# An audio tower on eight cores: values in narrow products, the quantiser on VectorE, 2 KB weight rows, new orders, half of the shift subtraction on GpSimd

**Profile.** How to read it: one execution, slowest core, us unless ns; L and a number is a source line. 1 busy time by engine, 2 the same in 40 slices (tenths; PEclk the granted TensorE clock), 3 DMA queues, 4 the chain that set the end, 5 groups by cost and what they waited for, 6 DMA issues and landing times.

```text
span 57.4 us, 1402 instructions; the slowest of 8 cores (54.5 to 57.4 us)
## 1 busy us (share of the span) xinstructions
PE 45.9 (80%) x512; PEld 33.8 (59%) x512; DVE 34.8 (61%) x138; ACT 33.1 (58%) x99; POOL 17.1 (30%) x29
## 2 busy tenths in 40 slices
PE   4985259999999999887999999699999975635610
PEld 1313056997897696757897976477677844303200
DVE  1007240940720348999999799999999252368630
ACT  5300061110379349769997996969157899996000
POOL 6807007007999990400000000000059022050000
PEclk9999955556999999999999999999999999999955
DMA  0697999999920012000210100120000000000422
GB/s 0 120 308 82 252 325 322 331 373 321 315 69 20 0 29 61 1 0 0 73 41 23 46 23 0 44 57 1 0 0 0 0 0 11 0 0 33 150 91 91
DMA packets 4450, 5.19 MB, mean 90 GB/s; under 512 B 571, under 2 KB 2908, under 8 KB 4444
## 3 DMA queue, kind: packets, MB, share of 16 engines
q1 hardware_dynamic: 4444, 5.10, 30.4%
HBM read 4.05 MB, written 0.52 MB: 80 GB/s over the span
## 4 chain that ended last, share of the span: by engine, by line
PE 44%; ACT 20%; DVE 17%; issue 7%; DMA 6%; SPq 1%; DVEq 0%
PE ps L630 8%; PE ps L610 6%; DMA X<-in_x 6%; PE ps L646 6%; PE ps L682 5%; PE ps L655 5%; DVE top L509 5%; ACT k L397 4%; PE ps L695 4%; PE ps L705 4%; ACT qf L442 3%; ACT xiT L447 2%; PE ps L720 2%; ACT q_shift L439 2%; DVE z L541 2%
## 5 line engine op out<-in xcount | busy, mean ns | idle before, releaser
L338 POOL TENSOR_TENSOR h2b<-h,bias_rows 128x256 f32<-128x256 f32 x4 | 3.7, 931 | 23.0 <-DVE h L549 23.0
L509 DVE MAX8 top<-s 128x8 f32<-128x63 f32 x64 | 8.7, 209 | 1.5 <-ACT s L409 1.3
L646 PE MATMUL ps<-hnT,wqk 128*128 128x128 f32 x64 | 8.7, 281 | 0.8 <-ACT v_rows L404 0.6
L646 PEld LDWEIGHTS ps<-hnT,wqk 128*128 128x128 f32 x64 | 7.8, 191 | 1.9 <-ACT v_rows L404 0.8
L630 PE MATMUL ps<-cst,xsT 128*128 128x256 f32 x16 | 6.3, 512 | 1.8 <-issue 1.7
L682 PE MATMUL ps<-cst,z 128*128 128x128 f32 x32 | 6.4, 287 | 0.6 <-DVE z L541 0.5
L276 POOL TENSOR_TENSOR X<-X 128x256 f32<-128x256 f32 x6 | 4.3, 722 | 8.0 <-DMA X<-in_x 8.0
L397 ACT ACTIVATE k<-ps,bk_par,cst 128x128 f32<-128x128 f32 x16 | 6.5, 470 | 0.0
L423 ACT ACTIVATE prT<-ps 128x512 f32<-128x512 f32 x8 | 4.7, 614 | 2.3 <-PE ps L684 2.1
L487 DVE SCALAR_TENSOR_TENSOR h<-ps,cst,pos_bias 128x256 f32<-128x256 f32 x4 | 1.9, 483 | 6.8 <-PE ps L630 6.8
L684 PE MATMUL ps<-minus_big,cut 128*128 128x128 bf16 x32 | 5.8, 219 | 0.0
(11 more groups left out here) (67 smaller groups left out, 77.1 us busy)
## 6 DMA issues: line engine op xcount, KB each, us to landing
X<-in_x SPq DMA_DIRECT2D x8, 256.0 KB, 7.0
wqk<-in_w_qk SPq DMA_DIRECT2D x2, 256.0 KB, 7.3
v<-v_rows SPq DMA_DIRECT2D x16, 32.0 KB, 1.9
out<-y SPq DMA_DIRECT2D x4, 128.0 KB, 1.7
cst<-in_w_front SPq DMA_DIRECT2D x1, 325.0 KB, 5.5
wv<-in_w_v SPq DMA_DIRECT2D x1, 256.0 KB, 8.1
wo<-in_w_out SPq DMA_DIRECT2D x1, 256.0 KB, 7.7
tern_i<-in_w_ffn SPq DMA_DIRECT2D x1, 256.0 KB, 7.6
```

The costliest lines, as they stand in the source:

```text
L509: last = nc.vector.max(out=top8[:, t, i, g, :], in_=s[:, t, i, g, 0:N])
L646: last = nc.tensor.matmul(chunks_in_psum("qk", t, c)[:, o, :], wqk[:, c, ci, o, :], hnT[:, t, ci, :], start=(ci == 0), stop=(ci == CH - 1))
```

**Starting point.**

| what | before |
|---|---|
| median of 3 runs | 59.01 us (58.97 to 59.46) |
| the profiled execution | 59.21 us, span 57.4 us on its slowest core |
| spans of the 8 cores | 54.5 to 57.4 us |
| PE busy | 45.9 us (80%) |
| VectorE (DVE) busy | 34.8 us (61%) |
| ScalarE (ACT) busy | 33.1 us (58%) |
| GpSimd (POOL) busy | 17.1 us (30%) |
| values products, L655, 128x256 | 16 instructions, 4.4 us, mean 398 ns |
| copy of the values, L404, ScalarE | 4, mean 384 ns |

**Task.**

```python
def reference(x, ...):            # x: 64 x 250 x 256
    # 1 tokens: mean of 4 frames (63 tokens of 250 frames), 32 position features beside it
    sums = x.reshape(B, Mb, K, D).sum(axis=2)
    h = jnp.concatenate([sums / counts, fourier(pos)], axis=-1) @ W.T + b
    # 2 attention, 16 heads of 16 channels over 63 tokens; only the 6 largest scores of a row count
    q, k, v = split(layernorm(h) @ w_qkv + b_qkv)
    scores = jnp.einsum('bhnd,bhmd->bhnm', q, k) * 16 ** -0.5
    mask = 1 at the top_k(scores, 6) of each row
    attn = softmax(scores * mask - 1e9 * (1 - mask))
    h = h + jnp.einsum('bhnm,bhmd->bhnd', attn, v).reshape(B, N, C) @ w_out + b_out
    # 3 feed forward: input in 8-bit steps, weights -1, 0, 1
    x_int = clip(round(layernorm(h) / scale), -127, 127)
    return h + (x_int * scale) @ (ternary_weight - 1).T + bias
```

**Change tried.** The values product of a tile is done in eight products of 64 rows and 128 columns, whose results lie such that ScalarE copies them in two activations straight into the block layout; the DMA of the values is gone. The quantiser's steps of all four tiles are VectorE's. Token weights, values weights, output weights and ternary weights are laid out by the host with one row of 2 KB for each partition; the token weights have a transfer of their own, ahead of the constants, and the values weights are loaded after the tokens of tiles 2 and 3. GpSimd subtracts the shift for part 1 of every tile, with a semaphore for each part. All four orders are new, and the numbers of fill products are 22, 18, 4, 6 in place of 6, 28, 4, 8.

The host's layouts, semaphores that only change their names, and index changes of readers are left out of the diff.

```diff
--- before.py
+++ after.py
@@ -31,11 +31,11 @@
 F32_MAX = 3.4028234e38
 
 WARM_UP = (8,)
-FILL = (6, 28, 4, 8)
-
-
-
-C_TOK, C_ID, C_INV, C_EVEN, C_ODD, C_COLS = 0, 4 * P, 5 * P, 5 * P + 1, 5 * P + 2, 5 * P + 3
+FILL = (22, 18, 4, 6)
+
+
+
+C_ID, C_INV, C_EVEN, C_ODD, C_COLS, C_ALL = 0, P, P + 1, P + 2, P + 3, 192
 
 
 PARTS = 2
@@ -58,36 +58,36 @@
 
 ORDERS = {
     "pool": """
-        frames:0 frames:1 frames:2 frames:21 frames:3 frames:31 tern:0 hb:0 hb:1 hb:2 hb:3 h2b:0 h2b:1 h2b:2
-        h2b:3
+        frames:0 frames:1 frames:2 frames:21 frames:3 frames:31 hb:0 hb:1 hb:2 z:01 z:11 z:21 z:31 h2b:0
+        tern:0 h2b:1 hb:3 h2b:2 h2b:3
     """,
     "act": """
-        lsc:0 lv1:0 rs1:0 hnT:0 lv1:1 rs1:1 qk:0 qk:01 hnT:1 v:0 lv1:2 s:0 rs1:2 s:01 qk:1 qk:11 hnT:2 lv1:3
-        etop:0 rs1:3 v:1 s:1 s:11 qk:2 ln:0 hnT:3 qk:21 v:2 etop:1 qk:3 s:2 ln:1 s:21 qk:31 pT:0 pT:01 v:3
-        s:3 s:31 pT:1 etop:2 pT:11 oT:0 ln:2 etop:3 oT:1 ln:3 pT:2 pT:21 pT:3 oT:2 lv2:0 pT:31 rq:0 lv2:1
-        qfa:0 rq:1 oT:3 lv2:2 qfa:1 rq:2 xia:0 qfa:2 xia:1 lv2:3 rq:3 xia:2
+        lv1:0 rs1:0 hnT:0 lv1:1 rs1:1 qk:0 qk:01 hnT:1 s:0 lv1:2 rs1:2 s:01 qk:1 hnT:2 qk:11 etop:0 qk:2
+        lv1:3 s:1 ln:0 s:11 rs1:3 qk:21 v:0 v:1 hnT:3 etop:1 v:2 s:2 ln:1 s:21 qk:3 qk:31 pT:0 pT:01 etop:2
+        s:3 s:31 lsc:0 oT:0 pT:1 ln:2 pT:11 etop:3 oT:1 ln:3 pT:2 pT:21 v:3 lv2:0 rq:0 pT:3 pT:31 oT:2 lv2:1
+        rq:1 oT:3 lv2:2 rq:2 lv2:3 rq:3
     """,
     "dve": """
-        frames:01 pos:0 scl:0 h:0 st1:0 mv1:0 frames:11 hn:0 h:1 st1:1 mv1:1 hn:1 h:2 st1:2 mv1:2 max:0 hn:2
-        h:3 max:01 st1:3 ztop:0 mv1:3 cut:0 hn:3 den:0 max:1 max:11 shift:0 ztop:1 cut:1 z:0 den:1 z:01
-        max:2 shift:1 max:21 z:1 cut:2 z:11 ztop:2 max:3 max:31 den:2 ztop:3 cut:3 shift:2 den:3 z:2 shift:3
-        z:21 h2:0 z:3 h2:1 z:31 st2:0 st2:1 mv2:0 mv2:1 h2:2 st2:2 xi:0 mv2:2 xi:1 h2:3 st2:3 mv2:3 xi:2 y:0
-        qf:3 y:1 xi:3 y:2 xiT:3 y:3
+        frames:01 pos:0 h:0 st1:0 mv1:0 frames:11 hn:0 h:1 st1:1 mv1:1 hn:1 scl:0 h:2 st1:2 mv1:2 hn:2 max:0
+        max:01 ztop:0 h:3 den:0 st1:3 mv1:3 cut:0 max:1 hn:3 max:11 shift:0 ztop:1 z:0 den:1 cut:1 shift:1
+        max:2 z:1 max:21 ztop:2 cut:2 den:2 max:3 max:31 shift:2 ztop:3 z:2 den:3 cut:3 shift:3 h2:0 z:3
+        st2:0 mv2:0 h2:1 qf:0 xi:0 st2:1 mv2:1 xiT:0 qf:1 xi:1 h2:2 st2:2 h2:3 mv2:2 st2:3 mv2:3 xiT:1 qf:2
+        qf:3 xi:2 xi:3 y:0 xiT:2 xiT:3 y:1 y:2 y:3
     """,
     "pe": """
-        warm:0@7 pos:0@0 fill:0@7 tok:0@0<pos:0 tok:01@0 fill:1@7 tok:1@0<tok:0 tok:11@0 fill:2@7 hnT:0@1
-        fill:3@7 qk:0@1 qk:01@0<tok:1 hnT:1@2 tok:2@1<qk:0 v:0@3 tok:21@1 s:0@4 tok:3@1<tok:2 qk:1@3<v:0
-        tok:31@1 qk:11@4<s:0 v:1@1<tok:3 hnT:2@3<qk:1 s:1@4 qk:2@1<v:1 hnT:3@3 qk:21@4<s:1 v:2@1<qk:2 qk:3@3
-        s:2@4 qk:31@1<v:2 pT:0@3<qk:3 pT:01@4<s:2 v:3@1<qk:31 s:3@4<pT:01 pT:1@1<v:3 pT:11@3 pv:0@4<s:3
-        pv:1@3 proj:0@4 proj:1@3 pT:2@1 pT:21@5 pT:3@1<pT:2 pv:2@5 pT:31@1<pT:3 proj:2@5 pv:3@1 xiT:0@5
-        proj:3@1 xiT:1@3 ff:0@1<proj:3 ff:1@3 xiT:2@5 ff:2@5 xiT:3@3 ff:3@3
+        warm:0@4 fill:0@4 tok:0@5 pos:0@3 tok:01@5 fill:1@4 tok:1@6 fill:2@4 tok:11@6 hnT:0@7 fill:3@4
+        qk:0@6<tok:1 qk:01@4 tok:2@0 hnT:1@1 tok:21@0 s:0@3 qk:1@7 qk:11@0<tok:2 hnT:2@4<s:0 tok:3@6
+        tok:31@6 qk:2@7 s:1@0 qk:21@5 v:0@7<qk:2 v:1@6<tok:3 hnT:3@1 v:2@0 s:2@2 qk:3@1 qk:31@6 pT:0@3<s:2
+        pT:01@0 pT:1@1<qk:3 s:3@4 pT:11@3<pT:0 pv:0@0 v:3@5<s:3 proj:0@4 pv:1@0 pT:2@6 pT:21@3 proj:1@2
+        pT:3@0 pT:31@6<pT:2 pv:2@4 xiT:0@0<pT:3 pv:3@2 proj:2@5 proj:3@0<xiT:0 xiT:1@5<proj:2 ff:0@4 ff:1@3
+        xiT:2@5 xiT:3@7 ff:2@6 ff:3@5
     """,
 }
 
 
-def audio_tower(nc, x, w_pos, w_front, w_qk, w_v, w_out, b_rows, w_ffn, out):
+def audio_tower(nc, x, w_pos, w_tok, consts, w_qk, w_v, w_out, b_rows, w_ffn, out):
     T = x.shape[0]
-    D = w_v.shape[1]
+    D = w_v.shape[1] // 2
     N = 63
     HD = D // HEADS
     PAIRS = HEADS // 2
...
@@ -147,8 +147,7 @@
         hnT = sb("hnT", [P, T, CH, P])
         q = sb("q", [P, T, CH, P])
         k = sb("k", [P, T, CH, 2, 2, 64])
-        v_rows = sb("v_rows", [P, T, 2, P])
-        v = sb("v", [P, T, 2, 2, HD, PAIRS])
+        v = sb("v", [P, T, 2, PAIRS, 2, HD])
         s = sb("s", [P, T, PARTS, HPP, 64])
         top8 = sb("top8", [P, T, PARTS, HPP, 8])
         etop = sb("etop", [P, T, PARTS, HPP, TOP])
...
@@ -279,6 +278,11 @@
             eng.tensor_tensor(xsT[:, t, c, :], X[:, t, c, 0:P], X[:, t, c, P:2 * P], ALU.add).then_inc(xs_done[c][t], 1)
 
         by_scalar = {t for name, t, _, _, _ in order(ORDERS["act"]) if name == "qfa"}
+        def z_of(eng, t, i):
+            eng.wait_ge(shift_done, t + 1)
+            eng.tensor_tensor(keys(z, t, i), keys(s, t, i),
+                              shift[:, t, i, :].unsqueeze(2).broadcast_to([P, HPP, N]), ALU.subtract).then_inc(z_done[i][t], 1)
+
         block = ctx.enter_context(nc.Block())
 
         @block.sync
@@ -293,24 +297,18 @@
 
             load_chunk(0, 0)
             load_chunk(0, 1)
+            sp.dma_start(wtok[:, :, :].rearrange("p c n -> p (c n)"), w_tok).then_inc(tok_w_in, 16)
             sp.dma_start(pos[:, :], w_pos).then_inc(pos_in, 16)
-            sp.dma_start(cst[:, :], w_front).then_inc(consts_in, 16)
+            sp.dma_start(cst[:, :], consts).then_inc(consts_in, 16)
             load(1)
             for c in range(CH):
                 sp.dma_start(wqk[:, c].rearrange("p i o n -> p (i o n)"), w_qk[c]).then_inc(qk_w_in[c], 16)
-            sp.dma_start(wv[:, :, :], w_v.rearrange("(c p) o -> p c o", p=P)).then_inc(v_w_in, 16)
             load(2)
             load(3)
-            sp.dma_start(wo[:, :, :], w_out.rearrange("(c p) o -> p c o", p=P)).then_inc(out_w_in, 16)
-            sp.dma_start(tern_i[:, :, :], w_ffn.rearrange("(c p) o -> p c o", p=P)).then_inc(ffn_w_in, 16)
+            sp.dma_start(wv[:, :, :].rearrange("p c o -> p (c o)"), w_v).then_inc(v_w_in, 16)
+            sp.dma_start(wo[:, :, :].rearrange("p c o -> p (c o)"), w_out).then_inc(out_w_in, 16)
+            sp.dma_start(tern_i[:, :, :].rearrange("p c o -> p (c o)"), w_ffn).then_inc(ffn_w_in, 16)
             sp.dma_start(bias_rows[:, :, :], b_rows.unsqueeze(0).broadcast_to([P, 2, D])).then_inc(b_rows_in, 16)
-            sp.wait_ge(v_cleared, 1)
-            for t in range(T):
-                sp.wait_ge(v_rows_done, t + 1)
-                for b in range(2):
-                    for par in range(2):
-                        sp.dma_start(v[64 * par:64 * par + 64, t, b, par, :, :].rearrange("p d j -> p (d j)"), v_rows[64 * b:64 * b + 64, t, par, :])\
-                            .then_inc(v_done[t], 16)
             for t in range(T):
                 sp.wait_ge(y_done, t + 1)
                 sp.dma_start(out[t], y[:, t, :]).then_inc(y_out, 16)
@@ -337,11 +335,14 @@
                 pool.wait_ge(h2_done, t + 1)
                 nc.gpsimd.tensor_tensor(h2b[:, t, :], h2[:, t, :], b_ffn, ALU.add).then_inc(h2b_done, 1)
 
+            def subtract_shift(t, i):
+                z_of(pool, t, i)
+
             def ternary(t, i):
                 pool.wait_ge(ffn_w_in, 16)
                 nc.gpsimd.tensor_scalar(ternT[:, :, :], tern_i[:, :, :], -1.0, None, ALU.add).then_inc(ternT_done, 1)
 
-            steps = {"frames": frames, "tern": ternary, "hb": residual_1, "h2b": residual_2}
+            steps = {"frames": frames, "tern": ternary, "z": subtract_shift, "hb": residual_1, "h2b": residual_2}
             for name, t, i, _, _ in order(ORDERS["pool"]):
                 steps[name](t, i)
 
@@ -400,9 +401,15 @@
                 last.then_inc(qk_done, 1)
 
             def copy_v(t, i):
+
+                if t == 0:
+                    act.wait_ge(v_cleared, 1)
                 act.wait_ge(v_ps, t + 1)
-                nc.scalar.activation(v_rows[:, t, :, :].rearrange("p a n -> p (a n)"), in_psum("v", t)[:, 0:D], ACT.Copy)\
-                    .then_inc(v_rows_done, 1)
+                for par in range(2):
+                    last = nc.scalar.activation(
+                        v[64 * par:64 * par + 64, t, :, :, par, :].rearrange("p b j d -> p (b j) d"),
+                        in_psum("v", t)[64 * par:64 * par + 64, 0:D].rearrange("p (j d) -> p j d", d=HD), ACT.Copy)
+                last.then_inc(v_done, 1)
 
             def copy_s(t, i):
                 act.wait_ge(s_ps, t + 1)
@@ -537,11 +544,7 @@
                     .then_inc(mask_done, 1)
 
             def subtract_shift(t, i):
-                dve.wait_ge(shift_done, t + 1)
-                nc.vector.tensor_tensor(
-                    keys(z, t, i), keys(s, t, i),
-                    shift[:, t, i, :].unsqueeze(2).broadcast_to([P, HPP, N]), ALU.subtract)\
-                    .then_inc(z_done, 1)
+                z_of(dve, t, i)
 
             def attended(t, i):
                 dve.wait_ge(hb_done, t + 1)
...
@@ -625,7 +628,7 @@
                     .then_inc(pos_bias_ps, 1)
 
             def token_products(t, c):
```

(53 more changed lines are left out.)

**Effect.** The edit saved 6.2% of the run time.

The changed kernel takes 55.5 us (55.43 to 55.57) beside 59.23 us of the kernel before in the same comparison: a ratio of 0.938, 95% interval 0.927 to 0.948. The spans of the eight cores in the profiled execution are 52.8 to 53.8 us, where before they were 54.5 to 57.4 us.

The account below looks back on a forecast made before the run. The prediction took TensorE and VectorE to bind the middle and ScalarE alone the end, from 46 us on. Start 1.0, middle 0.9 and end 1.5 sum to 3.4 us off 59.0: 55.6 us, range 54.0 to 57.8 us.

Parts of the forecast that it names:

- the start: Up to the first transpose: 18 fill products where 28 took 2.99 us, about 1.0 us gained.
- the end: Last stage: one VectorE quantiser operation of 0.41 us replaces 1.15 us of steps and hand-overs; 1.5 us gained.
- the middle: VectorE loses four subtractions, 2.8 us, to GpSimd; only 0.9 us counted, what TensorE idled between 28 and 40 us and a little after.
- The way to a slower kernel: Narrow values products not overlapping on a full TensorE add 4.4 us: 60.0 us; slower by over 1% given 0.06.

**Why the prediction was right, and where it was not.**

The forecast was 55.6 us and 55.5 us were measured, but none of the three terms that made it up came about as forecast. Between the slowest cores the start gave 2.6 us where 1.0 was forecast, the end 0.3 us where 1.5 was forecast, and the middle 1.0 us for 0.9, by another mechanism. A term that was too small and one that was too large cancelled; that the sum agrees to 0.1 us is luck.

**The main cause is the start of TensorE.** Before the change TensorE waited for the position rows and then for 325 KB of constants, with 6 fill products between. On four of eight cores it then worked wholly or mostly at half of 2.4 GHz while the first two tiles were made ready: the 28 fills took 3.19 us on the slowest core and 1.81 us on the fastest, and the slowest core, which sets the time, began VectorE's first search at 21.79 us, others at 18.2. The changed kernel puts 22 fills directly behind the warm-up, the position product behind the first token product, and the token weights in a transfer of their own; no core lost the clock in the start, and the latest first search was at 19.22 us. That is 2.57 of the 3.82 us between the slowest cores' last rows. With the old fill numbers alone put back the changed kernel took 57.69 us, 2.2 us more, and the half clock was back on seven of eight cores. The start alone, built into the kernel before, gave 57.73 us, a ratio of 0.967 where the whole change has 0.938: a little over half of the gain. The other 2.2 us, down to 55.5 us, stand between the slowest cores of these two kernels as 0.6 us up to the first search, 1.3 us from there to the last subtraction and 0.4 us behind it. The Trainium skill says in "TensorE: Matmul & The Clock Gate", What's actually happening, that the throttled state is the default and that activity releases it. The traces agree: in the kernel before four cores still ran the position product and the first 6 fills at half (0.82 us in place of 0.52), and two others, which had run them at full, fell to half after waits of 1.64 and 1.73 us for the first token product.

**The start was forecast at 1.0 us, by a reason that was too small.** The prediction counted ten fill products fewer ahead of the second tile's product. At full clock these are 0.6 us (1.81 and 1.22 us). It took the 2.99 us of the 28 fills in the chain as their own price and did not ask why one of them cost 107 ns, nor what the other cores paid; the half clock stood in the page's clock row, and the spans of 54.5 to 57.4 us beside each other.

**Each part of the start gives little alone.** The new fill numbers alone in the kernel before gave 58.39 us (ratio 0.989), since the fills still stood behind the wait for the position rows and made the first product late. With the first steps in the new order too, the ratio was 0.997, its interval 0.991 to 1.003: the fills ended early, five cores waited 1.2 to 1.7 us for the constants, and those five lost the clock. With the weights in a smaller transfer ahead of the rest, and the scale constants computed later, all cores kept it. How long a wait costs the clock was not settled: a wait of 1.2 us was followed by the loss on one core, and waits of up to 1.8 us passed without it on others. The new start does not exclude the loss either: in the changed kernel with three tiles' quantiser steps put back on ScalarE, which leaves the start as it is, one core waited 1.76 us, took 2.13 us for its 18 fills in place of 1.22, and came to its first transposition at 14.54 us.

**The middle was forecast at 0.9 us and gave 1.0 us, but not by the subtraction on GpSimd.** The prediction had GpSimd take 2.8 us off VectorE, beside it, and counted of that what TensorE idled from 28 to 40 us and a little after, 0.9 us; by the windows of the trace that is 0.7 us, or 0.8 us up to 44 us. While GpSimd subtracted, VectorE's own half took 1.39 to 1.52 us; once, where VectorE came to it only as GpSimd ended, it took 0.71 us. The timeline of the changed kernel, tiles 0 and 1:

```profile
26.46 1.03 POOL L283 TENSOR_TENSOR z<-s,shift 128x504 f32<-128x504 f32 x1 [5.89 <-DVE shift L534]
26.51 1.52 DVE L283 TENSOR_TENSOR z<-s,shift 128x504 f32<-128x504 f32 x1
...
29.33 1.09 DVE L516 MAX8 top<-s 128x8 f32<-128x63 f32 x8
...
29.49 1.03 POOL L283 TENSOR_TENSOR z<-s,shift 128x504 f32<-128x504 f32 x1 [2.00 <-DVE shift L534]
...
30.34 0.71 DVE L283 TENSOR_TENSOR z<-s,shift 128x504 f32<-128x504 f32 x1
```

The search (MAX8), which reads one tensor, ran beside GpSimd's second subtraction at its usual 1.09 us; the subtraction, which reads two, did not. The trace of the kernel before had the sign: its last subtraction took 0.88 us in place of 0.67, beside a sum of GpSimd (43.07 us, below). With all eight halves on VectorE the kernel took 55.53 us, the same. The Trainium skill, "SBUF — State Buffer", SBUF: two separate sides, says that GpSimd and a VectorE operation with two SBUF inputs, or in a two-port mode, take a shared port pair in turns, each for its whole instruction; by that rule, the trace agrees: GpSimd's four took 1029 ns each, and in the three that overlapped VectorE's half ended 0.54 us behind GpSimd's, where such a half takes 0.67 us alone. My estimate of 1.2 to 1.8 us for GpSimd's half was too high, as it went by a mean of 0.93 us for 256 elements that held such waits itself (the shortest took 0.72 us); but the step that failed is that it would run beside VectorE's.

**The middle's 1.0 us comes from the new orders, and most of it is work that was moved out of the stretch.** It is there with the old fills (21.2 us from the first search to the last subtraction), with the subtraction on VectorE (21.1 to 21.5 us), with the values as before (21.2 to 21.5 us) and with the quantiser back on ScalarE (21.2 to 21.3 us), and absent in the kernel before with the new start (22.1 to 22.7 us). VectorE is idle for only 0.5 us of this stretch before and 0.2 us after, so its own rows tell the rest. On the slowest core of the kernel before:

```profile
22.81 0.40 DVE L502 TENSOR_SCALAR hn<-h,mv,rstd 128x256 f32<-128x256 f32 x1
...
32.24 1.10 DVE L509 MAX8 top<-s 128x8 f32<-128x63 f32 x8 [0.41 <-ACT s L409]
...
42.73 0.42 DVE L549 TENSOR_TENSOR h<-ps,hb 128x256 f32<-128x256 f32 x1
43.07 0.88 DVE L541 TENSOR_TENSOR z<-s,shift 128x504 f32<-128x504 f32 x1
```

And of the changed kernel, where the first search starts at 19.22 us and the last subtraction ends at 40.41 us:

```profile
18.65 0.64 DVE L509 TENSOR_SCALAR hn<-h,mv,rstd 128x256 f32<-128x256 f32 x1 [0.60 <-ACT rstd L369]
...
40.95 0.42 DVE L552 TENSOR_TENSOR h<-ps,hb 128x256 f32<-128x256 f32 x1
```

From the start of one step to that of the next, the normalisation of the third tile (0.31 us) now stands ahead of the first search, where VectorE had been waiting, and the residual sum of the second tile (0.34 us) stands behind the last subtraction, in the last stage. The wait of 0.41 us for copied scores is gone, and the subtractions take 4.9 us in place of 5.1. Other steps take some 0.3 us more. So VectorE, not TensorE, set the length of the middle, and 0.34 us of the 1.0 us are no gain but a step that the last stage now carries. These are readings of the two timelines; no single step was put back. The 2 KB rows of the values, output and ternary weights were not put back either; no wait for these weights shows on any core of the two kernels.

**The end was forecast at 1.5 us and gave 0.3 us.** The prediction put 0.41 us of VectorE for 1.15 us of ScalarE on each tile and followed the last tile through as if VectorE were free. VectorE was 3.3 of every 4 us busy from 40 to 48 us, one residual sum had come into the stage, and the first tile's scaling took 0.82 us and its rounding 0.69 us in place of 0.41 and 0.29 us, beside GpSimd's conversion of the weights and its residual sum. With the conversion moved to an idle time of GpSimd the last stage took 10.4 us in place of 11.1 us and the kernel 54.8 us (ratio 0.918). The quantiser alone moved to VectorE in the kernel before left the stage at 11.2 to 11.8 us and took 58.73 us (ratio 0.985, interval 0.970 to 1.000).

**The way to a slower kernel, by narrow products of the values that do not overlap, was rightly held to be weak.** Sixteen narrow instructions cost 4.2 / 4 = 1.05 us for each tile, no more than the wide ones, so they overlapped in pairs. With the old values the changed kernel took 55.73 us (ratio 0.943, interval 0.933 to 0.953). The prediction counted nothing for taking the first values product out of the way of the first scores; the first transposition to the first search went from 7.4-7.6 us to 6.4-7.6 us, 0.6 us in the mean but nothing on the slowest core.

**What to carry to other kernels.**

Where a program on several cores is timed by the slowest, compare the cores' starts before anything else: a group of identical products that costs 1.8 times as much on one core (3.19 and 1.81 us here) points to the clock, and what the engine waited for ahead of it is the place to work. Fills gave most here where they began before the wait and the data landed soon behind them, so treat the order of steps, the number of fills and the size of the first transfer as one change, not three. Before a shorter stretch between two marks is called a gain, see which steps still stand in it. Before work is handed to GpSimd beside a busy VectorE, look for a pair of overlapping rows with two inputs in memory: an offload that doubles its partner's time is worth nothing (55.53 us without it, 55.5 us with it), and work without a deadline belongs where VectorE is not on the chain.

**What the runs showed that was not expected.**

- The granted clock of the records missed some slow stretches. In the kernel before, core 1 shows 1.00 from 7 to 16 us, but its 28 fills took 3.19 us, as on the core that shows 0.50. Durations of identical products were the surer sign. The same holds for the first products of every run: 22 fills took 1.46 to 2.55 us at a shown clock of 1.00.
- Single-input operations on 256 elements, the scaling and the rounding, were also held up by GpSimd: each ended 0.15 us behind GpSimd's instruction. The rounding began at 42.64 us, GpSimd's sum ended at 42.43 + 0.75 = 43.18 us, and the rounding at 43.33 us.
- How much an order costs when the work behind it moves: with the quantiser back on ScalarE and VectorE's order left as it was, the last stage took 14.9 to 15.7 us in place of 11.0 to 11.2, and the kernel 60.07 us (ratio 1.017), more than before the change.
